# Output projection by attention head with accumulating scatters, and the feed-forward input turned inside the down product

## The chip, the cores and the metric

The kernel runs on one core of a Trainium2 chip. The metric is the device time of one execution in microseconds (us). The profiled execution is one such run, traced by the hardware profiler, and rows of the trace are quoted with line numbers of the kernel before.

## The reference

One transformer block with adaptive layer norm, for x of shape 4 x 2048 x 512 (B, L, D), 16 heads of 32 columns, so 64 pairs of batch and head. Only the 409 queries of largest norm are attended in each pair; all other rows of the attention output are zero before the output projection. The feed-forward part quantises its inputs in blocks of 16 to a four-bit grid.

```python
out_sel = einsum("bul,bld->bud", softmax(Q_sel K^T / sqrt(32)), V)      # 409 rows per head
out_full[bh, top_idx] = out_sel                                        # zeros elsewhere
attn = out_full.reshape(B, L, 512) @ Wo.T + bo
x = x + ga * attn
h = layernorm(x) * (1 + cb) + sb
ffn = fp4(silu(fp4(h) @ Wg.T) * (fp4(h) @ Wu.T)) @ Wd.T                # hidden width 1408
x = x + gb * ffn
```

## The kernel before

The program has four parts in a row, on in-order engines whose instruction order is written by hand: queries, keys and values (to about 643 us), `attend` (to about 1570 us) and `feed_forward` (to the end). The names below are the names of functions in the code; a name with an index, such as `down(t-2)`, is the call for that tile or head.

`attend` goes through 64 heads, one a slot. A slot has eight steps k. At each step TensorE computes `scores` (L1614: two matmuls of 410 columns), ScalarE takes the exponential (L1517), and at odd steps TensorE weighs the values of two earlier steps (`weigh`, L1625, eight matmuls). Even steps hold the odds and ends of other heads: `turn_queries` (L1562), the products whose maxima VectorE reduces (`scores_for_max`, L1576 and L1580), `gather_last` (L1592), `rows` (L1601), `turn_output` (L1636). ScalarE also copies `take_queries` (L1507), `take_top` (L1512) and `take_output` (L1523). VectorE divides by the row sums (L1440 to L1447). GpSimd adds the value bias and writes each head's 409 rows of 32 floats to `o_d` by four indirect scatters (L1373), and fetches later heads' queries by four indirect gathers (L455). `o_d` was filled with zeros first.

`feed_forward` goes through 64 tiles of 128 tokens, one a slot t, three tiles deep. TensorE does in a slot: `turn_x(t)` (L2146, turns the quantised input), `turn_hidden(t-2)` (L2170), `attention_out(t+1)` (L2137 to L2139: 12 matmuls of 512 columns, the output projection), `gate_up(t)` (L2158 to L2160: 72 matmuls in three groups), `turn_a(t+2)` (L2131) inside it, and `down(t-2)` (L2180 to L2182: 33 matmuls in chunks of 12, 12 and 9). VectorE splits turned tiles into high and low halves (`low_of_x` L1872, `low_of_a` L1877, `low_of_hidden` L1925), takes products (`take_attention` L1885, `take_down` L1933), computes moments (L1890, L1892), normalises (L1896), multiplies gate and up (`hidden` L1919), and quantises twice: `quantise_h` for the 512-wide input and `hidden_units`, `hidden_add` and `hidden_take` for the 1408-wide hidden tile. Each quantisation is a chain: largest magnitude of a block (L1782), scale (L1785), reciprocal (L1787), multiply (L1789), mask of exponent bits (L1796), magic number (L1798), add (L1800), subtract (L1804). GpSimd does `result(t-3)` (L2044, gb times the product, plus x), `residual` (L2013 multiplies by ga, L2017 adds x), `modulate` (L2021 to L2027, with the reciprocal root and the products with cb and sb), `scale_hidden` (L2038) and `scale_h` (L2032). ScalarE does the high halves (L2084, L2078, L2096) and the silu (L2090). Loads are issued by SP, in order.

Of the kernel before, what the change touches and what calls it, by code (L numbers as in the profile page):

```python
# [5 lines left out]
ALU = mybir.AluOpType  # L6
# [477 lines left out]
def keys_values(nc, keep, io, scratch, con, proj, h_hi, h_lo, early, ahead):  # L484
# [32 lines left out]
    with ExitStack() as stack:  # L517
# [5 lines left out]
        zeros = m.sb("zeros", [P, D], F32)  # L523
# [50 lines left out]
        bias_loaded, ones_set, zeros_set = keep.sem("bias_loaded"), keep.sem("ones_set"), keep.sem("zeros_set")  # L574
# [80 lines left out]
        with nc.Block() as block:  # L655
            @block.sync
            def _(sp):
# [72 lines left out]
                sp.wait_ge(zeros_set, 1)  # L730
# [5 lines left out]
                for s in range(BLOCKS):  # L736
# [16 lines left out]
                    if 1 <= s < 1 + PER_B:  # L753
                        sp.dma_start(o_blocks[s - 1], zeros[:, :].unsqueeze(1).to_broadcast([P, TB, D]))\
# [53 lines left out]
            def _(ve):  # L808
# [422 lines left out]
def attend(nc, keep, scratch, con, ffn, early, ahead, shared, banks, then):  # L1231
# [13 lines left out]
    ROWS_AT = 6  # L1245
    CHUNKS_AT = {0: ((1, 3), (1, 4)), 2: ((1, 5), (1, 6)), 4: ((2, 0),), 6: ((2, 1), (2, 2))}
    with ExitStack() as stack:
# [9 lines left out]
        zeros = shared[:, at_o + QT * P:at_o + QT * P + D]  # L1257
# [17 lines left out]
        o_biased, o_stored = keep.sem("o_biased"), keep.sems("o_stored", 2)  # L1275
# [3 lines left out]
        o_rows = scratch["o"].rearrange("b l (h r) -> (b l h) r", r=HD)  # L1279
# [24 lines left out]
        with nc.Block() as block:  # L1304
            @block.sync
            def _(sp):

                f_front, f_run = then["sync"](sp, o_divided, o_stored)

                def load_k_max(h, u):  # L1310
# [13 lines left out]
                def load_weights(k):  # L1324
                    part, w = divmod(k, 3)
                    if w < 2:
                        sp.dma_start(ffn["gu"][part][w][:, :, :], scratch["gu"][part, w]).then_inc(con["f_in"], 16)
# [997 lines left out]
```

## Time and profile before

| | |
|---|---|
| runs before, us | 3253.91, 3257.5, 3257.19; median 3257.19 |
| profiled execution, us | 3259.14, with a span of 3257.3 |
| TensorE busy | 3149.7 us, 97% of the span |
| VectorE, ScalarE, GpSimd busy | 2546.4, 1141.7, 1563.6 us |
| attend, one head | 14.33 us |
| feed-forward, one tile | 26.04 us |

The profiled execution's own time lies 1.84 us above its span. Busy shares are averages over the whole program; the two long stages differ in what limits them, so the argument goes stage by stage.

### The profile page before, as it was taken

How to read it: one execution, taken by the hardware profiler on the slowest of the kernel's cores; microseconds unless marked ns; L12 is line 12 of the kernel's file. 1: busy time of each engine (PE TensorE's matmuls, PEld its weight loads, DVE VectorE, ACT ScalarE, POOL GpSimd, SP SyncE). 2: the span in 40 equal slices, each digit the busy share in tenths (PEclk: the TensorE clock that was granted, in tenths of full speed). 3: DMA queues.
4: the chain of work that ended last, by engine and by line, in shares of the span. 5: the costliest groups of instructions: out<-in, count | busy, mean ns of one | idle time of the engine just before them, and what ended most of it. 6: DMA issues, size and time to landing. Idle time of an engine off the chain costs nothing.

```text
span 3257.3 us, 49640 instructions
## 1 busy us (share of the span) xinstructions
PE 3149.7 (97%) x16552; PEld 1459.4 (45%) x16552; DVE 2546.4 (78%) x3750; ACT 1141.7 (35%) x1588; POOL 1563.6 (48%) x1420
## 2 busy tenths in 40 slices
PE   7999999799999999999999999999999999999998
PEld 3543454333333333333455555555555555555554
DVE  4658976566666666666799999988999899889995
ACT  6863333366666666665211111111111111111111
POOL 3432214356666666663544444444444444444442
PEclk9999999899999999999999999999999999999999
DMA  6858849854333333324100001101000001010000
GB/s 237 281 176 247 220 140 247 208 175 142 85 104 106 86 116 93 86 77 123 45 30 30 29 30 32 32 29 32 29 29 29 30 31 32 29 32 29 29 20 17
DMA packets 238230, 290.81 MB, mean 89 GB/s; under 512 B 94648, under 2 KB 150328, under 8 KB 237384
## 3 DMA queue, kind: packets, MB, share of 16 engines
q1 hardware_dynamic: 221768, 283.07, 29.3%
q0 software_dynamic: 16384, 6.76, 1.0%
q8 instruction: 42, 0.69, 0.1%
q14 instruction: 36, 0.29, 0.0%
HBM read 169.36 MB, written 111.70 MB: 86 GB/s over the span
## 4 chain that ended last, share of the span: by engine, by line
PE 74%; ACT 2%; DVE 2%; issue 1%; POOL 1%; DMA 0%; SPq 0%; ACTq 0%; POOLq 0%; DVEq 0%
PE bank L1625 12%; PE pair L2158 9%; PE pair L2160 9%; PE pair L2159 9%; PE pair L1614 7%; PE pair L1576 5%; PE bank L2182 4%; PE bank L2181 4%; PE bank L2180 4%; ACT shared L1517 2%; PE pair L2137 2%; PE pair L2138 2%; PE pair L2139 2%; PE bank L2170 1%; PE pair L2170 1%
## 5 line engine op out<-in xcount | busy, mean ns | idle before, releaser
L1412 DVE TENSOR_REDUCE top<-pair 128x1 f32<-128x1024 f32 x378 | 451.0, 1221 | 221.3 <-PE pair L1576 221.3
L1517 ACT ACTIVATE shared<-pair,p_bias 128x820 f32<-128x820 f32 x512 | 483.3, 944 | 375.4 <-PE pair L1614 375.2
L2158 PE MATMUL pair<-gu,xT_hi 128*128 128x512 f16 (+1 forms) x1536 | 555.0, 361 | 4.1 <-DVE bridge L1919 2.2
L2160 PE MATMUL pair<-gu,xT_lo 128*128 128x512 f16 (+1 forms) x1536 | 555.0, 361 | 0.0
L2159 PE MATMUL pair<-gu,xT_hi 128*128 128x512 f16 (+1 forms) x1536 | 555.0, 361 | 0.0
L1625 PE MATMUL bank<-shared,bridge 128*33 128x410 f32 x2048 | 404.5, 516 | 0.0
L1614 PE MATMUL pair<-q_exp,bridge 98*128 98x410 f16 x1024 | 268.1, 344 | 26.0 <-ACT shared L1517 25.4
L455 POOL DMA_INDIRECT q_sel<-q_d,chosen x256 | 246.6, 963 | 96.4 <-issue 80.5
L1373 POOL DMA_INDIRECT o_d<-o_rows,chosen x256 | 250.1, 977 | 81.5 <-issue 64.2
L2180 PE MATMUL bank<-dn,bridge 128*128 128x512 f16 x704 | 267.9, 380 | 0.0
L2181 PE MATMUL bank<-dn,bridge 128*128 128x512 f16 x704 | 267.8, 380 | 0.0
L2182 PE MATMUL bank<-dn,bridge 128*128 128x512 f16 x704 | 267.6, 380 | 0.0
L2090 ACT ACTIVATE silu<-pair 128x512 f32<-128x512 f32 (+1 forms) x128 | 69.6, 544 | 509.0 <-PE pair L2160 509.0
L1576 PE MATMUL pair<-bridge,q_max 96*128 96x512 f16 x756 | 209.4, 386 | 17.9 <-DVEq L1458 14.8
L2160 PEld LDWEIGHTS pair<-gu,xT_lo 128*128 128x128 f16 x1536 | 150.3, 98 | 153.9
L2158 PEld LDWEIGHTS pair<-gu,xT_hi 128*128 128x128 f16 x1536 | 150.3, 98 | 140.6 <-issue 3.5
L2159 PEld LDWEIGHTS pair<-gu,xT_hi 128*128 128x128 f16 x1536 | 150.3, 98 | 137.2
L2021 POOL TENSOR_SCALAR f_rstd<-f_mv 128x1 f32<-128x1 f32 x64 | 87.0, 1359 | 219.5 <-DVE f_mv L1892 219.5
L2084 ACT ACTIVATE xT_hi<-pair 128x512 f16<-128x512 f32 x64 | 38.2, 597 | 437.6 <-PE pair L2146 437.6
L1625 PEld LDWEIGHTS bank<-shared,bridge 128*33 128x33 f32 x2048 | 98.0, 110 | 204.5 <-issue 204.2
L1614 PEld LDWEIGHTS pair<-q_exp,bridge 98*128 98x128 f16 x1024 | 64.3, 97 | 264.5 <-ACT shared L1517 232.3
L2038 POOL TENSOR_TENSOR bridge<-bridge,q_scale 128x1408 f32<-128x1408 f32 x64 | 165.6, 2588 | 24.2 <-DVE bridge L1804 24.2
(270 smaller groups left out, 6007.1 us busy)
## 6 DMA issues: line engine op xcount, KB each, us to landing
bridge<-k_d SPq DMA_DIRECT2D x384, 128.0 KB
v_d<-v SPq DMA_DIRECT2D x16, 1056.0 KB, 9.7
bridge<-v_d SPq DMA_DIRECT2D x64, 264.0 KB, 2.7
x<-in_x SPq DMA_DIRECT2D x16, 1024.0 KB, 8.5
q_d<-q SPq DMA_DIRECT2D x16, 1024.0 KB, 4.3
a_in<-o_d SPq DMA_DIRECT2D x64, 256.0 KB, 2.6
f_x<-in_x SPq DMA_DIRECT2D x64, 256.0 KB, 2.6
out<-shared SPq DMA_DIRECT2D x64, 256.0 KB, 2.0
```

The source lines that it names most:

```text
L1373: pool.indirect_dma_start(o_rows, bass.IndirectOffsetOnAxis(ap=con["chosen"][0:n, t, h:h + 1], axis=0), o_rows_of[u][0:n, t, :], None).the ...
L1412: ve.tensor_reduce(top[:, t, half:half + 1], ps[:, :, :].rearrange("p a n -> p (a n)"), AX.X, ALU.max, negate=True).then_inc(max_done, 1)
L1517: act.activation(p32[k % PB][:, :, :], ps_exp[:, :, 0:NQ], ACT.Exp, bias=con["p_bias"][:, 0:1], scale=scale).then_inc(p_done, 1)
L1576: last = pe.matmul(ps[:, s, :], q_max[u][:, t * P:(t + 1) * P], k_max[u][:, at:at + 512], start=True, stop=True)
L1614: last = pe.matmul(ps_exp[:, s, 0:NQ], k_exp[u][:, at:at + P], q_exp[u][:, :], start=True, stop=True)
L1625: last = pe.matmul(ps_out[at:at + VCOLS, 0:NQ], v_tok[u][:, t, :], p32[k % PB][:, s, :], start=k == 0, stop=k == STEPS - 1)
L2158: pe.matmul(o, xT_hi[:, c, :], w_hi[:, c, c0:c0 + n], start=c == 0, stop=False)
L2159: pe.matmul(o, xT_hi[:, c, :], w_lo[:, c, c0:c0 + n], start=False, stop=False)
L2160: last = pe.matmul(o, xT_lo[:, c, :], w_hi[:, c, c0:c0 + n], start=False, stop=c == KC - 1)
L2180: pe.matmul(ps_d[:, :], hT_hi[:, c, :], w_hi[:, c, :], start=c == 0, stop=False)
L2181: pe.matmul(ps_d[:, :], hT_hi[:, c, :], w_lo[:, c, :], start=False, stop=False)
L2182: last = pe.matmul(ps_d[:, :], hT_lo[:, c, :], w_hi[:, c, :], start=False, stop=c == FC - 1)
```

## The change

**In `attend`** each head is projected on its own. After the division VectorE adds the value bias (from a small `bv_head` loaded by SP), and splits the rows into halves of 16 bits (`o_split`: three more VectorE operations). `turn_back` (four small matmuls, at step 2) turns them, VectorE copies them out (`take_back`), and four `project` matmuls (96 rows of contraction, 512 columns) multiply them by that head's part of the output weights, which SP loads for each head (`load_wo`, three DMAs). They stand at the odd steps, directly behind `scores` and ahead of `weigh`. ScalarE copies each product to `o_tile` (`take_rows`, four a head), and GpSimd scatters rows of 512 floats with addition into `o_d`, by token, one head strictly after the other's landing. `o_d` is filled with `bo` rather than zeros. `turn_queries` moves behind the first product of its step. `o_tile` lies in the memory of the down weights, so these are loaded only when all scatters have landed, in SP's queue ahead of the load of x for tile 3.

**In `feed_forward`** `turn_a`, `attention_out`, `high_of_a`, `low_of_a` and `take_attention` are gone; `residual` multiplies the loaded tile directly. `turn_x(t+1)` stands inside `down(t-2)`, behind its first chunk of 12 matmuls, and `low_of_x(t+1)` inside `hidden_units(t)`. The magic-number operation of the hidden tile moves to ScalarE (`magic`), the hidden add and subtract take its maximum along, and the scale operation (L1785) becomes a scalar-tensor-tensor operation that reads the lower bound 1e-12 from a tile `least` in SBUF. `last` (the seam between the stages) interleaves the projections of heads 61 to 63 and their scatters with the first tile.

```diff
+    PROJECT_AT = {5: (-2, 0, False), 7: (-2, 1, True), 1: (-3, 2, True), 3: (-3, 3, False)}
...
                     for t in range(QT):
                         n = rows_of(t, TOP)
-                        pool.indirect_dma_start(o_rows, bass.IndirectOffsetOnAxis(ap=con["chosen"][0:n, t, h:h + 1], axis=0),
-                                                o_rows_of[u][0:n, t, :], None).then_inc(o_stored[u], 16)
+                        pool.wait_ge(o_taken, h * QT + t + 1)
+                        if t == 0:
+                            for k in range(QT):
+                                need(pool, o_stored[k], 16 * h)
...
+                        pool.indirect_dma_start(o_rows, bass.IndirectOffsetOnAxis(ap=token[0:n, t, h:h + 1], axis=0),
+                                                o_tile[h % 2][t][0:n, :], None, compute_op=ALU.add).then_inc(o_stored[t], 16)
...
+                def take_rows(h, u, t, bank):
+                    n = rows_of(t, TOP)
+                    act.wait_ge(o_proj, h * QT + t + 1)
+                    need(act, o_stored[t], h * 16 - 16)
+                    act.activation(o_tile[u][t][0:n, :], bank[0:n, :], ACT.Copy, scale=1.0 / (W_UP * O_UP)).then_inc(o_taken, 1)
...
+                def project(h, u, t, bank, loaded, taken):
...
+                    pe.matmul(bank[0:n, :], oT[u][:, t * P:t * P + n], wo_head[u][:, :], start=True, stop=True).then_inc(o_proj, 1)
+
+                def project_in_turn(i, u, k):
...
+                        if k == 1 and has(i, 2):
+                            pe.wait_ge(qsel_done, i + 3)
+                        if k == 7 and has(i, 1):
+                            pe.wait_ge(rows_done, i + 2)
...
                         elif k > 1 and k % 2 == 1:
-                            for c in (k - 3, k - 2):
-                                weigh(i, u, c, in_turn(i, u, 0))
...
+                            project_in_turn(i, u, k)
+                            weigh(i, u, k - 3, in_turn(i, u, 0))
+                            weigh(i, u, k - 2, in_turn(i, u, 0))
...
                 sp.wait_ge(divided, BH)
                 load_vector(5, "gb")
...
+                for k in range(QT):
+                    sp.wait_ge(stored[k], 16 * BH)
+                for part in range(2):
+                    sp.dma_start(ffn["dn"][part][:, :, :], scratch["dn"][part]).then_inc(con["f_in"], 16)
...
-        ve.tensor_scalar(sc[:, :], am[:, :], 1.0 / 6.0, 1e-12, ALU.mult, ALU.max).then_inc(step, 1)
+        ve.scalar_tensor_tensor(out=sc[:, :], in0=am[:, :], scalar=1.0 / 6.0, in1=least[:, 0:nb], op0=ALU.mult,
+                                op1=ALU.max).then_inc(step, 1)
...
         def residual(t, t4, b):
-            hold(pool, y_done, t + 1, pool_held)
-            pool.tensor_tensor(y[:, :], y[:, :], vec["ga"][:, b, :], ALU.mult).then_inc(ga_done, 1)
+            pool.wait_ge(fa_in[t4 % 2], in_turn(t, t4))
+            if has(t, -1):
+                hold(pool, x2_done, t, pool_held)
+            pool.tensor_tensor(y[:, :], a_in[t4 % 2][:, :], vec["ga"][:, b, :], ALU.mult).then_inc(ga_done, 1)
...
-        def down(t):
+        def down(t, turn=None):
             need(pe, z_done, t)
...
             for k, (c0, n) in enumerate(T2_CHUNKS):
+                if k == 1 and turn is not None:
+                    turn_x(turn)
                 pe.wait_ge(t_lo, turn2_at(t, k) + 1)
...
-                down(t - 2)
+                down(t - 2, t + 1 if has(t, 1) else None)
```

Three places show what moves. On TensorE in the loop of `attend`, the rows of steps 3 and 4 were these, where L1614 is `scores`, L1625 `weigh`, L1592 `gather_last` and L1576 `scores_for_max`:

```order
L1614 MATMUL pair<-q_exp,bridge 128x410 x2
L1625 MATMUL bank<-shared,bridge 33x410 x4
L1614 MATMUL pair<-q_exp,bridge 128x410 x2
L1592 MATMUL bank<-by_group,same_row 32x4
L1576 MATMUL pair<-bridge,q_max 128x512 x2
```

They are now, with `scores` at L1671, `project` at L1714, `weigh` at L1682 and `turn_back` at L1704; these rows run from step 1 to step 4:

```order
L1714 MATMUL bank<-wo_head,oT 128x512
L1682 MATMUL bank<-shared,bridge 33x410 x4
L1671 MATMUL pair<-q_exp,bridge 128x410 x2
L1631 MATMUL pair<-bridge,q_max 128x512 x2
L1635 MATMUL pair<-bridge,q_max 26x512 x4
L1704 MATMUL bank<-ident,o_split 96x128 x3
L1704 MATMUL bank<-ident,o_split 96x26
L1671 MATMUL pair<-q_exp,bridge 128x410 x2
L1714 MATMUL pair<-wo_head,oT 25x512
L1682 MATMUL bank<-shared,bridge 33x410 x4
L1671 MATMUL pair<-q_exp,bridge 128x410 x2
```

A `project` now stands between `scores` and the `weigh` of each odd step, and `turn_back` at the end of step 2.

On TensorE in the feed-forward loop, `turn_x` (L2146) stood behind the last matmul of `down` (L2182), and `turn_hidden` (L2170) and `attention_out` (L2137 on) came after it:

```order
L2180 MATMUL bank<-dn,bridge 128x512
L2181 MATMUL bank<-dn,bridge 128x512
L2182 MATMUL bank<-dn,bridge 128x512
L2146 MATMUL pair<-ident,q_xq 128x128 x4
L2170 MATMUL bank<-ident,bridge 128x128 x4
L2137 MATMUL pair<-wo_hi,aT_hi 128x512
```

Now `turn_x` (L2221) of the next tile stands behind 12 of the 33 matmuls of `down` (L2259 to L2261), with 21 of them behind it:

```order
L2259 MATMUL bank<-dn,bridge 128x512
L2260 MATMUL bank<-dn,bridge 128x512
L2261 MATMUL bank<-dn,bridge 128x512
L2221 MATMUL pair<-ident,q_xq 128x128 x4
L2259 MATMUL bank<-dn,bridge 128x512
L2260 MATMUL bank<-dn,bridge 128x512
```

On VectorE, the end of a slot's quantisation of the hidden tile stood like this, with the scale at L1785, `take_down` at L1933 and `low_of_x` at L1872 behind it:

```order
L1782 TENSOR_REDUCE q_amax<-bridge 128x88
L1785 TENSOR_SCALAR q_scale<-q_amax 128x88
L1787 RECIPROCAL q_inv<-q_scale 128x88
L1789 SCALAR_TENSOR_TENSOR bridge<-bridge,q_inv 128x1408
L1933 SCALAR_TENSOR_TENSOR bridge<-bank,shared 128x512
L1872 TENSOR_TENSOR xT_lo<-pair,xT_hi 128x512
```

Now the scale (L1885) reads `f_least` beside the maxima, `low_of_x` (L1974) stands inside the chain, the mask (L2001) directly behind it, and `take_down` (L2030) after both:

```order
L1885 SCALAR_TENSOR_TENSOR q_scale<-q_amax,f_least 128x88
L1888 RECIPROCAL q_inv<-q_scale 128x88
L1974 TENSOR_TENSOR xT_lo<-pair,xT_hi 128x512
L1892 SCALAR_TENSOR_TENSOR bridge<-bridge,q_inv 128x1408
L2001 TENSOR_SCALAR bridge<-bridge 128x1408
L2030 SCALAR_TENSOR_TENSOR bridge<-bank,shared 128x512
```

## Rows read from the trace of the kernel before

**Rows 1.** Stretch, length, busy PE PEld DVE ACT POOL, PEclk, DMA share, GB/s

```profile
700.00:1500.00 800.00, 779.71 (x4359) 265.88 (x4358) 545.28 (x950) 494.52 (x616) 498.84 (x611) 1.00 0.37 104
1700.00:3200.00 1500.00, 1500.00 (x7833) 785.85 (x7832) 1350.89 (x1673) 242.91 (x458) 713.90 (x519) 1.00 0.09 29
```
**Rows 2.** TensorE in one head of attend: start us, us, operation

```profile
1001.01 0.51 PE L1614 MATMUL pair<-q_exp,bridge 98*128 98x410 f16 x2
1001.46 1.57 PE L1625 MATMUL bank<-shared,bridge 128*33 128x410 f32 x8
1002.96 0.52 PE L1614 MATMUL pair<-q_exp,bridge 98*128 98x410 f16 x2
1015.34 0.51 PE L1614 MATMUL pair<-q_exp,bridge 98*128 98x410 f16 x2
```
**Rows 3.** ScalarE in the same head

```profile
1000.86 0.50 ACT L1512 ACTIVATE q_exp<-bank 2x410 f16<-2x410 f32 x1
1004.44 0.50 ACT L1507 ACTIVATE q_max<-bank 96x410 f16<-96x410 f32 x1
```
**Rows 4.** Costliest groups: busy us, mean ns, idle before and its releaser

```profile
L1373 POOL DMA_INDIRECT o_d<-o_rows,chosen x256 | 250.1, 977 | 81.5 <-issue 64.2
L1614 PEld LDWEIGHTS pair<-q_exp,bridge 98*128 98x128 f16 x1024 | 64.3, 97 | 264.5 <-ACT shared L1517 232.3
```
**Rows 5.** TensorE in one feed-forward tile

```profile
2307.09 0.38 PE L2180 MATMUL bank<-dn,bridge 128*128 128x512 f16 x1
2314.22 0.60 PE L2146 MATMUL pair<-ident,q_xq 128*128 128x128 f32 x4
2340.26 0.60 PE L2146 MATMUL pair<-ident,q_xq 128*128 128x128 f32 x4
```
**Rows 6.** VectorE in the same tile

```profile
2315.68 0.68 DVE L1933 SCALAR_TENSOR_TENSOR bridge<-bank,shared 128x512 f32<-128x512 f32 x1
2322.90 1.63 DVE L1800 TENSOR_TENSOR bridge<-bridge 128x1408 f32<-128x1408 f32 x1
2327.79 0.55 DVE L1896 TENSOR_SCALAR f_h<-shared,f_mv,f_rstd 128x512 f32<-128x512 f32 x1 [0.77 <-POOL f_rstd L2023]
2331.41 0.69 DVE L1782 TENSOR_REDUCE q_amax<-f_h 128x32 f32<-128x512 f32 x1 [0.49 <-POOL f_h L2027]
2332.13 1.83 DVE L1785 TENSOR_SCALAR q_scale<-q_amax 128x32 f32<-128x32 f32 x1
2334.38 0.69 DVE L1789 SCALAR_TENSOR_TENSOR q_xn<-f_h,q_inv 128x512 f32<-128x512 f32 x1
```
**Rows 7.** GpSimd in the same tile

```profile
2316.54 1.27 POOL L2044 TENSOR_TENSOR shared<-shared,bridge 128x512 f32<-128x512 f32 x1 [4.30 <-DVE bridge L1933]
2320.48 1.64 POOL L2017 TENSOR_TENSOR shared<-f_x,bridge 128x512 f32<-128x512 f32 x1 [0.24 <-POOL bridge L2013]
2330.11 1.27 POOL L2027 TENSOR_TENSOR f_h<-f_h,vec_sb 128x512 f32<-128x512 f32 x1 [0.25 <-POOL f_h L2025]
2331.33 2.59 POOL L2038 TENSOR_TENSOR bridge<-bridge,q_scale 128x1408 f32<-128x1408 f32 x1
2337.62 1.06 POOL L2032 TENSOR_TENSOR q_xq<-q_xn,q_scale 128x512 f32<-128x512 f32 x1 [3.70 <-DVE q_xn L1804]
```
**Rows 8.** GpSimd and VectorE at one place near the seam

```profile
1564.13 1.27 POOL L2017 TENSOR_TENSOR x<-f_x,bridge 128x512 f32<-128x512 f32 x1
1564.51 1.43 DVE L1789 SCALAR_TENSOR_TENSOR q_xn<-f_h,q_inv 128x512 f32<-128x512 f32 x1
```
**Rows 9.** Busy by stretch around stalls of TensorE; columns as in the first group

```profile
1526.00:1529.00 3.00, 0.43 (x4) 0.14 (x2) 0.49 (x3) 0.94 (x1) 0.00 (x0) 0.98 0.70 170
1529.00:1535.00 6.00, 5.90 (x18) 1.84 (x18) 2.19 (x5) 0.94 (x1) 1.87 (x3) 0.50 0.03 11
1590.90:1592.90 2.00, 0.19 (x2) 0.00 (x0) 2.00 (x4) 0.82 (x2) 1.82 (x2) 1.00 0.60 232
```
**Rows 10.** DMA issues: out and in, engine, count, KB each, us to landing

```profile
dn<-dn_d SPq DMA_DIRECT2D x2, 1408.0 KB, 7.4
```

More of the change, by code:

```diff
@@ L1308, in _, with load_wo @@
                 f_front, f_run = then["sync"](sp, o_divided, o_stored)
+                def load_wo(h):
+                    need(sp, o_proj, (h - 1) * QT)
+                    c, at = h % H // QT, h % QT * HD
+                    for k, part in enumerate((0, 0, 1)):
+                        sp.dma_start(wo_head[h % 2][k * HD:(k + 1) * HD, :], wo[part][at:at + HD, c, :]).then_inc(wo_in[h % 2], 16)
                 def load_k_max(h, u):
@@ L1571, in scores_for_max @@
                     need(pe, max_done, h * CH + c - 1)
+                    if c == 1 and (not isinstance(h, int) or h >= 4):
+                        pe.wait_ge(o_taken, (h - 4) * QT + 1)
                     ps = ps_max[(u + c) % 2]
@@ L1776, in has, with block_units @@
         return not isinstance(t, int) or 0 <= t + d < NT
-    def block_units(ve, t, n, src, am, sc, inv, xn, step, free):
+    def block_units(ve, t, n, src, am, sc, inv, xn, step, free, sign=1.0, between=None):
         nb = n // BLK
@@ L1856, in run @@
             load_a(2, 2)
[L1857 removed]
+            drive(sp, slot, last)
             for u in range(2):
@@ L2000, in run @@
             drive(ve, slot, last)
-        return low_of_a, take_attention, moments, normalise, quantise_h, low_of_x, run
+        return hidden, moments, normalise, quantise_h, low_of_x, run
     def gpsimd(pool):
@@ L2097, in high_of_hidden, with magic @@
                            ACT.Copy, scale=H_UP).then_inc(t_hi, 1)
+        def magic(t):
+            act.wait_ge(q2_step, t * QS + 5)
+            act.activation(mg2[:, :], mg2[:, :], ACT.Copy, scale=ROUND).then_inc(q2_step, 1)
         def slot(t, t4, b1, b2, b_z):
-            if not at(t, 0):
-                high_of_x(t)
+            if at(t, 0):
+                return
+            high_of_x(t)
+            if not at(t, 1):
+                magic(t - 1)
             if has(t, -2):
@@ L2105, in slot @@
             gate(t, 0)
+            if at(t, 1):
+                magic(0)
             if has(t, -2):
@@ L2108, in slot @@
             gate(t, 1)
-            if at(t, 0):
-                high_of_a(3)
-            elif has(t, 2) and not at(t, 1):
-                high_of_a(t + 2)
             gate(t, 2)
         def last():
+            magic(NT - 1)
             for t in (NT - 2, NT - 1):
@@ L2186, in slot @@
             if at(t, 0):
-                attention_out(2)
-                gate_up(0, 1)
-                turn_a(3, 3)
-                gate_up(0, 2)
                 return
-            turn_x(t)
+            if at(t, 1) or at(t, 2):
+                turn_x(t)
             if at(t, 1):
@@ L2223, in run @@
             drive(pe, slot, last)
-        return turn_a, attention_out, turn_x, gate_up, run
-    return {"sync": sync, "vector": vector, "gpsimd": gpsimd, "scalar": scalar, "tensor": tensor}
+        return turn_x, gate_up, run
+    return {"wo": proj[3], "sync": sync, "vector": vector, "gpsimd": gpsimd, "scalar": scalar, "tensor": tensor}
 def build(nc, io):
```

325 lines of the change are left out of this document (179 added, 146 removed).

## The prediction

> **What bounds the kernel now.** I read the busy times by stage first, then the timeline of one head and of one tile, engine by engine. In both long stages TensorE is what the others wait on: in `attend` it is busy 779.71 of 800 us, in the feed-forward stage all of 1500, at the full granted clock of 1.00 (2.4 GHz) [rows 1]. The next engine there is VectorE with 1351 of 1500.
>
> In `attend` a head takes 14.33 us (1001.01 to 1015.34), and an odd step 1.95 us (1001.01 to 1002.96) [rows 2]; the four odd steps are 7.80, so an even step is (14.33 - 7.80)/4 = 1.63. In an odd step the eight `weigh` matmuls follow `scores` without a gap: TensorE sets its length, and whatever is put in comes on top. In an even step TensorE waits for the exponential, the releaser of most of `scores`' idle time (232 us) [rows 4]: there small matmuls are free.
>
> In the feed-forward stage a tile takes 26.04 us from `turn_x` to `turn_x` (2314.22 to 2340.26), and 33 matmuls of 512 columns take 7.13 (2307.09 to 2314.22), 0.216 each [rows 5].
>
> **Attend, costs.** Four `project` matmuls a head at odd steps: 4 x 0.216 = 0.86 us. `turn_back` stands at an even step, in the wait for the exponential: 0.05, where it would be some 0.45 without that cover. A project in the shared bank waits for ScalarE's copy out of it. At step 7 `take_top` ends at 1001.36, `weigh` starts at 1001.46 [rows 2, 3]: no wait, or a tenth. At step 1 `take_queries` ends at 1004.94 [rows 3], just ahead of its `weigh` too, but `turn_queries` moves behind two matmuls of 512 columns, so the copy ends up to 0.43 later. I take 0.3 for the two waits (0 to 0.6). What is queued behind a waiting project is `weigh`, which only makes the step longer. Sum 1.21 a head, times 61.5 heads (246 of 256 projects lie in slots): +74 us; bounds 0.86 and 2.0 (should every exponential be late behind `take_rows` as well), +53 to +123. The three new VectorE operations and ScalarE's four copies of some 0.6 (0.50 for 410 columns [rows 3]) fit beside: the two are busy 68% and 62% of the stage [rows 1]. GpSimd loses the bias addition and keeps four scatters of 977 ns [rows 4].
>
> **Feed-forward, the removed work.** TensorE loses 12 x 0.216 + 0.43 = 3.0 us a tile, so alone it would need 23.0 us. 60 tiles of that would be -180 us. I don't expect it, because the change ties a ring: `turn_x(t+1)` stands in `down`, ahead of 21 of its matmuls, whose product `result` needs; `residual` of the tile after next follows `result` on GpSimd's queue; and from it runs the whole chain to the next `turn_x`. Its length from rows, `turn_x` starting at 0:
>
> - `turn_x` 0.43, 21 matmuls 4.54, the last one's tail 0.17, release 0.13 (estimate), `take_down` 0.68: 5.95 [rows 5, 6]
> - 0.18 to `result`, 1.27 (2316.36 to 2316.54, then to 2317.81): 7.40 [rows 6, 7]
> - `residual`: 1.27 as `result`, 0.24, and 1.27 for the second (it took 1.64 where VectorE disturbed it): 10.18 [rows 7]
> - `hidden_add`, 1.63 [rows 6], becomes ready at about 8 and holds the memory port that VectorE and GpSimd share. It can push the second part of `residual` back by 0 to 1.6; I take 1.0: 11.2
> - moments, `hidden_take` and the reciprocal root: in the trace the add ends at 2324.53, `normalise` starts at 2327.79, 3.3: 14.5 [rows 6]
> - `normalise` to the end of `modulate`: 2327.79 to 2331.38, 3.6: 18.1 [rows 6, 7]
> - `quantise_h`: 2331.41 to the start of `scale_h` at 2337.62, 6.2: 24.3 [rows 6, 7]
> - `scale_h` 1.06 and a release of 0.07: 25.5 [rows 7]
>
> So 25.5 instead of 26.04: 60 x -0.54 = -32 us (24.5 to 26.1 with the add's two bounds, -92 to +4). TensorE then idles some 2.5 us a tile, in front of `turn_x`.
>
> In that ring 1.65 us are one wait. The scale of 128x32 takes 1.83 us where it overlaps `scale_hidden`, and ends with it (2333.96 against 2333.92) [rows 6, 7]. The change gives it a second input from SBUF. The nearest row for such a form is the multiply with two SBUF inputs: at 1564.51 it took 1.43 instead of 0.69, ending 0.54 after the GpSimd product that ran from 1564.13 to 1565.40 [rows 6, 8]. It was held until that product was over. So I leave the wait in; without it the ring would be 23.9.
>
> The Trainium skill speaks of this in two ways. Advanced Engine Details and Errata (VectorE Performance Modes, Mode Summary) names only VectorE's two-port modes as interfering with GpSimd; by that the new form would run free, for a sum of 3209. GPSIMD Engine Reference (1. Specifications) also names instructions with two SBUF inputs; by that it stays held, for 3308. The held multiply above agrees with the latter.
>
> The magic operation on ScalarE runs while TensorE is in `down`, and ScalarE is 16% busy there [rows 1].
>
> **The seam.** Scatters of heads 60 and 61 (four issues of 0.98 and gaps, about 5 us each [rows 4]) stand on GpSimd ahead of `residual(2)`; and the down weights, two loads of 7.4 us [rows 10], come after the last scatter and ahead of the load for tile 3. Part of this lies under `gate_up`. I take +12 us, between 0 and 21 (5, 2 x 7.4, and by its size 1.3 for the load, nothing hidden).
>
> Near 1526 us TensorE stalled and the granted clock then was 0.50 (1.2 GHz) for 6 us [rows 9]. The down weights no longer load in `attend`, and heads last longer, so that this may go: -3, between -6 and 0.
>
> **Sum.** 3259.1 (the profiled execution's own time) + 74 - 32 + 12 - 3 = 3310. That execution lies 2 us above the median, so **3308 us**, some 1.6% slower. Less than 0.2%, 6.5 us, a measurement here can't tell from no change.
>
> **Rivals.**
>
> *The scale operation is not held (faster).* Place: L1885 beside `scale_hidden`. The ring shrinks by 1.65: 3308 - 60 x 1.65 = 3209 us. For it: the changed form. Against it: the held multiply of the same form. It decides the sign when the ring falls under 26.04 - 83/60 = 24.7 us, 83 being what `attend` and the seam add. Chance 0.27, with any other shortening of that size.
>
> *The clock falls in each pause.* A pause of 2.5 us a tile lies between the pause of 1.8 us that left the clock at 1.00 (1590.9 to 1592.9) and that of about 2.6 us behind which it was 0.50 for 6 us [rows 9]. Half speed for 6 us costs up to 3 us, all in the ring, since the 21 matmuls follow the pause. In half the tiles: 3308 + 30 x 3 = 3398; in all, 3488. Chance 0.18.
>
> *The scatters bound `attend`.* A head's scatter must land before the next one's starts: 409 rows of 2 KB, 0.84 MB, read and written. At the rate of the plain 1.4 MB loads (7.4 us) [rows 10] that is 4.4 us, beside 5 of issue, in a head of 15.5. It decides when landing takes over 10 us beyond the issue, more than twice that rate. At 20 us a head it would add 4.5 x 61 = 275: 3580. Chance 0.05.
>
> *The parts cancel.* Projects without waits save 21 of the 74, an add that holds nothing brings another 60; half of both, and a seam at 2, give 3308 - 40 - 10 = 3258, within 0.2% of before. Chance 0.08.
>
> The forecast itself gets 0.42, with a range of its own of 3275 to 3345 (ring 25.0 to 26.1, head 1.0 to 1.5). The whole range, 3195 to 3410, leaves out the tail of the faster case (0.06), the scatters, and the clock falling in most tiles (0.09 more). Faster 0.28, same 0.07, slower 0.65.
>
> **What would show it.** After the change: a head of 15.5 us, with `weigh` later in odd steps; feed-forward tiles of 25.5 us, with TensorE idle some 2.5 us in front of `turn_x`, released by `scale_h`; the scale still 1.8 us long beside `scale_hidden`; a granted clock of 1.00 in between. A short scale, a tile under 24.7, or a clock under 0.95 in the feed-forward stage would prove the forecast wrong, each pointing at its rival; so would GpSimd waiting for landed scatters in `attend`.

## The result, and the profile after

The changed kernel takes 3412.19 us (median of 8 runs, 3408.60 to 3415.45) against 3256.68 for the kernel before (8 runs, 3253.66 to 3259.06): a ratio of 1.0477, 95% interval 1.0466 to 1.0489. The profiled execution has a span of 3407.4 us, 150.1 more than before. The forecast was 3308.

The busy times by stage, in the columns of [rows 1], of the kernel after:

```profile
700.00:1500.00 800.00, 799.53 (x4465) 284.05 (x4465) 575.62 (x1087) 559.30 (x779) 571.48 (x520) 1.00 0.74 155
1800.00:2400.00 600.00, 547.88 (x2646) 273.67 (x2645) 457.78 (x574) 112.97 (x177) 290.25 (x198) 0.94 0.10 29
```

In `attend` TensorE is now busy without a hole, at the full clock. In the feed-forward stage it is busy 548 of 600 us, and the granted clock is 0.94 on average; before, it was busy throughout, at 1.00.

Where the 150 us lie: the first `gate_up` of tile 0 starts at 1637.78 (before: 1572.87), +64.9 up to there. From it to the first `gate_up` of tile 3 it takes 85.3 us (1723.05 - 1637.78) instead of 68.0 (1640.90 - 1572.87), +17.2. From there to the end it takes 1684.4 instead of 1616.4, +68.0. The forecast had +71, +12 and -32.

**Attend.** TensorE in one head of the kernel after, start us and us, to be held against [rows 2]; L1671 is `scores`, L1714 `project`, L1682 `weigh`:

```profile
1001.67 0.52 PE L1671 MATMUL pair<-q_exp,bridge 98*128 98x410 f16 x2
1002.13 0.39 PE L1714 MATMUL pair<-wo_head,oT 96*25 96x512 f16 x1
1002.44 1.57 PE L1682 MATMUL bank<-shared,bridge 128*33 128x410 f32 x8
1003.95 0.52 PE L1671 MATMUL pair<-q_exp,bridge 98*128 98x410 f16 x2
...
1017.09 0.52 PE L1671 MATMUL pair<-q_exp,bridge 98*128 98x410 f16 x2
```

The odd step takes 2.28 us (1001.67 to 1003.95; the next three 2.17, 2.22 and 2.22) where it took 1.95, and a head 15.42 (1001.67 to 1017.09) where it took 14.33: +1.09. The even steps are what they were, 6.53 in sum, with `turn_back` in them.

**Feed-forward.** `turn_x` of two tiles, the earlier of them and the matmul of `down` behind it, and the row of the later:

```profile
2312.70 0.65 PE L2221 MATMUL pair<-ident,q_xq 128*128 128x128 f32 x4 [2.09 <-POOL q_xq L2123]
2313.19 0.57 PE L2259 MATMUL bank<-dn,bridge 128*128 128x512 f16 x1
...
2339.98 0.65 PE L2221 MATMUL pair<-ident,q_xq 128*128 128x128 f32 x4 [2.36 <-POOL q_xq L2123]
```

A tile takes 27.28 us (2312.70 to 2339.98), and TensorE stands for 2.09 and 2.36 us in front of `turn_x`, waiting for `scale_h`. Here are the stretches of the first pause and behind it, with busy times and the granted clock (third column from the right) as in [rows 9]:

```profile
2310.60:2312.60 2.00, 0.01 (x1) 0.00 (x0) 1.93 (x4) 0.00 (x0) 1.06 (x1) 1.00 0.00 0
2312.70:2314.10 1.40, 1.40 (x7) 0.85 (x8) 1.33 (x3) 0.60 (x1) 0.00 (x0) 0.70 0.00 0
2314.10:2316.70 2.60, 2.60 (x8) 0.94 (x7) 2.56 (x4) 0.00 (x0) 0.00 (x0) 0.51 0.00 0
2316.80:2318.80 2.00, 2.00 (x11) 0.92 (x10) 0.69 (x1) 1.28 (x1) 0.00 (x0) 1.00 0.00 0
```

The clock is still 1.00 in the pause, and falls to the lower level of 0.50 (1.2 GHz) within the first microsecond or so behind it; some 3 us later it is back. In these 3 us TensorE does the first of the 21 matmuls of `down` that stand behind `turn_x`. All 21 take 6.22 us, from 2313.19 to 2319.41 (the first `turn_hidden`), where 21 x 0.216 = 4.54 would do.

VectorE and GpSimd in the same tile follow, in the order of the ring (L2030 `take_down`, L2135 `result`, L2005 `hidden_add`, L2108 the second part of `residual`, L1985 `normalise`, L2118 the end of `modulate`, L2129 `scale_hidden`, L1885 the scale, L2123 `scale_h`):

```profile
2319.61 0.69 DVE L2030 SCALAR_TENSOR_TENSOR bridge<-bank,shared 128x512 f32<-128x512 f32 x1 [2.12 <-PE bank L2261]
...
2321.88 2.56 DVE L2005 SCALAR_TENSOR_TENSOR bridge<-bridge 128x1408 f32<-128x1408 f32 x1
...
2328.95 0.55 DVE L1985 TENSOR_SCALAR f_h<-shared,f_mv,f_rstd 128x512 f32<-128x512 f32 x1 [0.77 <-POOL f_rstd L2114]
...
2333.28 1.84 DVE L1885 SCALAR_TENSOR_TENSOR q_scale<-q_amax,f_least 128x32 f32<-128x32 f32 x1
...
2320.47 1.26 POOL L2135 TENSOR_TENSOR shared<-shared,bridge 128x512 f32<-128x512 f32 x1 [7.90 <-DVE bridge L2030]
...
2323.04 2.53 POOL L2108 TENSOR_TENSOR shared<-f_x,bridge 128x512 f32<-128x512 f32 x1
...
2331.26 1.27 POOL L2118 TENSOR_TENSOR f_h<-f_h,vec_sb 128x512 f32<-128x512 f32 x1 [0.25 <-POOL f_h L2116]
2332.49 2.59 POOL L2129 TENSOR_TENSOR bridge<-bridge,q_scale 128x1408 f32<-128x1408 f32 x1
2338.78 1.06 POOL L2123 TENSOR_TENSOR q_xq<-q_xn,q_scale 128x512 f32<-128x512 f32 x1 [3.71 <-DVE q_xn L1907]
```

`hidden_add` and the second part of `residual` overlap, and both are longer (2.56 and 2.53 us, where the add took 1.63 in [rows 6] and a product of this size takes 1.27). The scale takes 1.84 us and ends with `scale_hidden` (2335.12 against 2335.08), as in [rows 6, 7].

The fall does not come behind every such pause. From tile 4 on, the clock went to 0.50 at 58 of the 60 `turn_x`, whose pauses last 1.9 to 2.7 us. At one of the other two, the pause was 2.31 us and the clock stayed at 1.00:

```profile
1823.67 0.65 PE L2221 MATMUL pair<-ident,q_xq 128*128 128x128 f32 x4 [2.31 <-POOL q_xq L2123]
...
1849.41 1.11 PE L2221 MATMUL pair<-ident,q_xq 128*128 128x128 f32 x4 [2.50 <-POOL q_xq L2123]
```

```profile
1823.70:1829.00 5.30, 5.30 (x28) 2.85 (x29) 4.65 (x6) 1.11 (x2) 0.00 (x0) 1.00 0.00 0
```

That tile took 25.74 us (1823.67 to 1849.41), 1.5 less than the one at 2312.70.

### The profile page after: what moved, and what is told of

It is laid out like the page before. It is cut to its first block, busy times and chain, and to the rows that moved or that the text cites. A ratio compares the mean times of both kernels' runs of the same rounds, so it can differ in the third digit from the quotient of the medians.

```text
span 3407.4 us, 50101 instructions
## 1 busy us (share of the span) xinstructions
PE 3162.7 (93%) x16040; PEld 1422.7 (42%) x16040; DVE 2456.5 (72%) x3815; ACT 1321.2 (39%) x1844; POOL 1739.4 (51%) x1357
## 4 chain that ended last, share of the span: by engine, by line
PE 43%; POOL 14%; DVE 14%; issue 8%; DMA 1%; ACT 1%; POOLq 1%; SPq 0%; DVEq 0%; ACTq 0%
PE bank L1682 11%; PE pair L1671 6%; PE pair L1631 5%; DVE q_scale L1885 3%; PE bank L2259 3%; PE bank L2260 3%; PE bank L2261 3%; POOL shared L2108 2%; POOL bridge L2104 2%; POOL f_rstd L2112 2%; PE pair L2235 2%; POOL q_xq L2123 2%; PE pair L2233 2%; PE pair L2234 2%; POOL f_h L2116 2%
## 5 line engine op out<-in xcount | busy, mean ns | idle before, releaser
L2233 PE MATMUL pair<-gu,xT_hi 128*128 128x512 f16 (+1 forms) x1536 | 556.4, 362 | 7.0 <-DVE xT_lo L1974 4.9
L1394 POOL DMA_INDIRECT o_d<-dn,token x256 | 400.1, 1563 | 231.0 <-ACT dn L1564 149.8
L1682 PE MATMUL bank<-shared,bridge 128*33 128x410 f32 x2048 | 404.6, 516 | 0.0
L2259 PE MATMUL bank<-dn,bridge 128*128 128x512 f16 x704 | 306.6, 436 | 0.0
L2260 PE MATMUL bank<-dn,bridge 128*128 128x512 f16 x704 | 305.1, 433 | 0.0
L2261 PE MATMUL bank<-dn,bridge 128*128 128x512 f16 x704 | 303.1, 431 | 0.0
L1671 PE MATMUL pair<-q_exp,bridge 98*128 98x410 f16 x1024 | 268.1, 344 | 5.6 <-ACT shared L1552 5.1
L1631 PE MATMUL pair<-bridge,q_max 96*128 96x512 f16 x756 | 219.6, 386 | 17.7 <-DVEq L1493 14.8
L2233 PEld LDWEIGHTS pair<-gu,xT_hi 128*128 128x128 f16 x1536 | 150.5, 98 | 150.8 <-DVE xT_lo L1974 4.8
L2123 POOL TENSOR_TENSOR q_xq<-q_xn,q_scale 128x512 f32<-128x512 f32 x64 | 68.2, 1065 | 238.2 <-DVE q_xn L1907 238.2
L2221 PE MATMUL pair<-ident,q_xq 128*128 128x128 f32 x256 | 46.8, 311 | 148.5 <-POOL q_xq L2123 148.5
L1682 PEld LDWEIGHTS bank<-shared,bridge 128*33 128x33 f32 x2048 | 98.1, 110 | 184.7 <-issue 183.5
L2186 ACT ACTIVATE bridge<-bridge 128x1408 f32<-128x1408 f32 x64 | 88.1, 1377 | 223.0 <-DVE bridge L2001 223.0
L2129 POOL TENSOR_TENSOR bridge<-bridge,q_scale 128x1408 f32<-128x1408 f32 x64 | 166.3, 2599 | 11.3 <-DVE bridge L2010 6.9
```

The costliest lines, as they stand in the source:

```text
L1394: pool.indirect_dma_start(o_rows, bass.IndirectOffsetOnAxis(ap=token[0:n, t, h:h + 1], axis=0), o_tile[h % 2][t][0:n, :], None, compute_op ...
L1631: last = pe.matmul(ps[:, s, :], q_max[u][:, t * P:(t + 1) * P], k_max[u][:, at:at + 512], start=True, stop=True)
L1671: last = pe.matmul(ps_exp[:, s, 0:NQ], k_exp[u][:, at:at + P], q_exp[u][:, :], start=True, stop=True)
L1682: last = pe.matmul(ps_out[at:at + VCOLS, 0:NQ], v_tok[u][:, t, :], p32[k % PB][:, s, :], start=k == 0, stop=k == STEPS - 1)
L2233: pe.matmul(o, xT_hi[:, c, :], w_hi[:, c, c0:c0 + n], start=c == 0, stop=False)
L2259: pe.matmul(ps_d[:, :], hT_hi[:, c, :], w_hi[:, c, :], start=c == 0, stop=False)
```

## Experiments

All ratios are to the kernel before, run on the same chip beside each experiment (medians of 3257.9 to 3258.5 us).

**fill10 and fill5: work in the pause.** Matmuls are added ahead of `turn_x`. The products go to a bank that nobody reads. fill10 has ten of them, fill5 five.

```diff
                 if k == 1 and turn is not None:
+                    for _ in range(10):
+                        pe.matmul(warm[:, :], hT_hi[:, 0, :], ffn["dn"][0][:, 0, :], start=True, stop=True)
                     turn_x(turn)
```

> The changed kernel with ten more matmuls of 512 columns (2.16 us at full speed) in down, between its first chunk and turn_x, into a bank that nobody reads: work for TensorE in the pause, of no use to the output. Theory of the pause: the 21 matmuls behind turn_x are slow because TensorE paused some 2.2 us before them; with the pause filled the granted clock stays at 1.00, the ring is the 25.5 to 25.6 us of the prediction, and 60 tiles lose 1.6 each: about 3315 us. Rival: the ring is 27.2 us for a reason outside TensorE (the magic operation on ScalarE, the shared port), and the low clock is only its mark: then the tile stays at 27.2 and the time at 3412, or rises.

> As fill10 with five more matmuls instead of ten (1.08 us), so that about half of the pause in front of turn_x is left. If a pause of 1.1 to 1.5 us leaves the clock at 1.00, the ring is 25.6 us again and the time that of fill10, 3307 within 8. If the clock falls for any pause of more than a fraction of a microsecond, 21 matmuls are slow again and the time is near 3400.

fill10 took 3307.41 us (ratio 1.0155, 1.0138 to 1.0171), fill5 3306.33 (1.0144, 1.0128 to 1.0160): 99 to 106 us less than the changed kernel (3406 to 3412, see x_ahead below), for more work. Stage and `turn_x` in fill10, then `turn_x` in fill5:

```profile
2000.00:2600.00 600.00, 596.11 (x3054) 302.87 (x3053) 481.49 (x609) 117.68 (x189) 312.34 (x215) 1.00 0.09 31
```

```profile
2019.13 0.65 PE L2221 MATMUL pair<-ident,q_xq 128*128 128x128 f32 x4
...
2044.86 0.65 PE L2221 MATMUL pair<-ident,q_xq 128*128 128x128 f32 x4 [0.34 <-POOL q_xq L2123]
```

```profile
2301.89 0.65 PE L2221 MATMUL pair<-ident,q_xq 128*128 128x128 f32 x4 [1.28 <-POOL q_xq L2123]
...
2327.42 0.65 PE L2221 MATMUL pair<-ident,q_xq 128*128 128x128 f32 x4 [1.22 <-POOL q_xq L2123]
```

The clock is 1.00 in both, and the tile 25.5 to 25.7 us (25.54 in the mean of 57 tiles of either). In fill5 a pause of 1.0 to 1.4 us is left in front of `turn_x`, and that doesn't lower the clock. So the long pause was the cause of the slow matmuls, though it did not lead to them every time (1823.67 above), and the slow matmuls of all that the ring was longer than forecast. Once the clock is kept, the forecast holds term by term: fill10 is at +63 us up to the first `gate_up` of tile 0, +15 from there to tile 3 and -32 from there to the end, for +71, +12 and -32.

**turn_k2: less of `down` in the ring.**

```diff
-                if k == 1 and turn is not None:
+                if k == 2 and turn is not None:
```

> The changed kernel with turn_x behind the second chunk of down, so that 9 and not 21 matmuls stand between turn_x and the end of down. Theory of the ring: it loses 12 x 0.216 = 2.6 us, 25.55 to 22.95, which is TensorE's own work (23.0); the pause goes, the clock stays at 1.00, a tile takes 23.0 to 23.5 and the time is about 3412 - 60 x 3.9 = 3180 us. Rival: the ring through result and residual isn't what turn_x waits for, but the chain from gate_up's second group through silu and quantise_h, or low_of_x behind turn_x is late for gate_up with only 9 matmuls between: tiles of 25 or more, 3290 us or more.

It took 3272.34 us (1.0044, 1.0029 to 1.0058), between the two. VectorE and `turn_x` in its trace, of one tile to the next:

```profile
2012.67 0.69 DVE L1907 TENSOR_TENSOR q_xn<-q_xn,q_magic 128x512 f32<-128x512 f32 x1
...
2013.87 1.62 DVE L1882 TENSOR_REDUCE q_amax<-bridge 128x88 f32<-128x1408 f32 x1
...
2016.97 1.61 DVE L1892 SCALAR_TENSOR_TENSOR bridge<-bridge,q_inv 128x1408 f32<-128x1408 f32 x1
2018.62 0.89 DVE L2001 TENSOR_SCALAR bridge<-bridge 128x1408 int32<-128x1408 int32 x1
2019.42 0.68 DVE L2030 SCALAR_TENSOR_TENSOR bridge<-bank,shared 128x512 f32<-128x512 f32 x1
...
2014.72 0.65 PE L2221 MATMUL pair<-ident,q_xq 128*128 128x128 f32 x4 [0.36 <-POOL q_xq L2123]
...
2039.73 0.65 PE L2221 MATMUL pair<-ident,q_xq 128*128 128x128 f32 x4 [0.48 <-POOL q_xq L2123]
```

The ring did get 9 matmuls in place of 21, the pause fell to 0.4 us and the clock is 1.00, but a tile takes 25.0 us and not 23.2. Another path had closed the ring at nearly the same length: from the last operation of `quantise_h` (2012.67) VectorE works without a gap through the third hidden product, the 1408-wide maximum, the multiply and the mask up to `take_down` (2019.42), which stands behind them in its queue, although its product was ready by about 2017.4 (2014.72 + 0.43 + 9 x 0.216 + 0.3, the prediction's estimate for the tail and the release). The expectation counted one ring, where there were two. TensorE's idle time moved with it: it waits 1.2 us a tile in front of the third group of `gate_up` (L2233, at 2030.01) for VectorE's `hidden` (L2016), which stands in the queue behind `normalise`. The rival's tile of 25 us came out, but not by either of the two causes that it named.

**scale_swap and scale_form: the scale beside `scale_hidden`.**

The first piece is scale_swap's, the second scale_form's.

```diff
             if has(t, -1):
-                scale_hidden(t - 1)
-            if has(t, 1):
-                scale_h(t + 1)
+            if has(t, 1):
+                scale_h(t + 1)
+            if has(t, -1):
+                scale_hidden(t - 1)
```

```diff
-        ve.scalar_tensor_tensor(out=sc[:, :], in0=am[:, :], scalar=1.0 / 6.0, in1=least[:, 0:nb], op0=ALU.mult,
-                                op1=ALU.max).then_inc(step, 1)
+        ve.tensor_scalar(sc[:, :], am[:, :], 1.0 / 6.0, 1e-12, ALU.mult, ALU.max).then_inc(step, 1)
```

> The changed kernel with scale_h ahead of scale_hidden on GpSimd's queue, so that nothing runs there while VectorE does the 128x32 scale. Theory of the shared port: the scale falls from 1.84 to 0.2 us, the ring from 25.55 to 23.9, TensorE's pause to about 0.9, and with so short a pause the clock stays at 1.00: tiles of 23.9 to 24.5, about 3412 - 60 x 3.0 = 3232 us. Rival: the scale's length has nothing to do with GpSimd's product: it stays 1.84 and the tile 27.2, 3412 us, or more, as scale_hidden now comes later.

> The changed kernel with the scale operation in its old form (one input from SBUF, the lower bound as a constant). Theory that both forms are held until GpSimd's product ends: 1.8 us in either, 3412 us within 4. Rival: the form with two inputs is held less or more than the old one: up to 1 us a tile, 3352 or 3472.

scale_form took 3404.26 us (1.0449, 1.0432 to 1.0466), and its scale 1.83 us: the same as in the changed kernel (which a later run put at 3406, see below). scale_swap took 3275.68 (1.0055, 1.0039 to 1.0072). Its VectorE and GpSimd, with `scale_h` at L2123 and `scale_hidden` at L2129:

```profile
2003.84 0.19 DVE L1885 SCALAR_TENSOR_TENSOR q_scale<-q_amax,f_least 128x32 f32<-128x32 f32 x1
...
2011.41 0.25 DVE L1885 SCALAR_TENSOR_TENSOR q_scale<-q_amax,f_least 128x88 f32<-128x88 f32 x1 [1.77 <-POOL bridge L2129]
...
2007.69 1.06 POOL L2123 TENSOR_TENSOR q_xq<-q_xn,q_scale 128x512 f32<-128x512 f32 x1 [4.61 <-DVE q_xn L1907]
2008.71 2.59 POOL L2129 TENSOR_TENSOR bridge<-bridge,q_scale 128x1408 f32<-128x1408 f32 x1
```

With no product on GpSimd beside it, the same form takes 0.19 us: it was held by GpSimd's product. The old form is held alike: it took 0.18 us in the kernel before at 1578.22, without a GpSimd product beside it, and 1.83 in [rows 6] and in scale_form. But the gain came out smaller than expected, a tile of 25.0 and not 23.9: the scale of the hidden tile now waits 1.77 us for `scale_hidden` (both use the same scales), which lengthens the second path found in turn_k2. The pause, 1.1 to 1.5 us here, left the clock at 1.00. Of the 131 to 137 us that it gains on the changed kernel, about 100 are that, by fill10.

**project_twice: the cost in attend, doubled.**

```diff
+                    pe.matmul(bank[0:n, :], oT[u][:, t * P:t * P + n], wo_head[u][:, :], start=True, stop=True)
                     pe.matmul(bank[0:n, :], oT[u][:, t * P:t * P + n], wo_head[u][:, :], start=True, stop=True).then_inc(o_proj, 1)
```

> The changed kernel with each project matmul issued twice into the same bank (the second writes the same values again): the suspected cost of the part in attend, doubled. Theory of the prediction, that an odd step is set by TensorE and a project comes on top with its own 0.216 us: 246 projects in slots and 10 at the seam, 256 x 0.216 = +55 us on 3412, 3467. Rival: what a project costs there is the wait for ScalarE's copies or the displacement of weigh, and its own time lies in an idle stretch: less than +20, 3432 or below.

It took 3455.99 us (1.0609, 1.0592 to 1.0626), +44 to +50 on the changed kernel's two medians. An odd step in its trace:

```profile
1004.06 0.52 PE L1671 MATMUL pair<-q_exp,bridge 98*128 98x410 f16 x2
1004.51 0.39 PE L1714 MATMUL pair<-wo_head,oT 96*25 96x512 f16 x1
1004.74 0.38 PE L1715 MATMUL pair<-wo_head,oT 96*25 96x512 f16 x1
...
1006.55 0.52 PE L1671 MATMUL pair<-q_exp,bridge 98*128 98x410 f16 x2
```

The step takes 2.49 us (1004.06 to 1006.55), 0.21 more than the same step above, and a head 16.28. So a project costs its own time on TensorE; about 0.05 each is left for waits in the changed kernel (1.09/4 - 0.216). The total is 5 to 11 us short of the 55 expected, and no row here says why.

**x_ahead, twice: the load behind the down weights.**

```diff
-            if has(t, 2):
+            if has(t, 2) and not at(t, 1):
                 load(t + 2, t4 + 2)
+            if at(t, 0):
+                load(3, 3)
```

> The changed kernel with SP's load of x for tile 3 issued ahead of the wait for the last scatter and of the down weights, not behind them. At the seam GpSimd's residual(3) waited 8.3 us for that load. Theory: this wait makes the stalls of 2.1 us (the third group of gate_up(2)) and 2.8 us (turn_x(3)), and they go: 3412 - 5 = 3407. Rival: the stalls there come from the scatters of heads 62 and 63 ahead of scale_h(2), and the load only lies beside them: no change within 2 us.

> The changed kernel itself, unaltered, beside x_ahead on one chip: scale_form and x_ahead both came out 8 us under its first time, 3412, though the trace showed only some 3 to 4 us in either. If that is a difference between calls, it comes out near 3405 to 3408 here; if those two edits are worth 8 us, at 3412 again.

> x_ahead once more, beside the unaltered changed kernel on one chip. If the load for tile 3 costs what the trace shows at turn_x(3), it is 3 us under after_again; if the 8 us are real, 8 under it; if the load was only beside other waits, equal to it.

x_ahead took 3404.66 us (1.0449, 1.0434 to 1.0464), which looked like 8 us gained. The unaltered changed kernel then took 3406.43 (1.0454, 1.0440 to 1.0469), and x_ahead beside it 3407.93 (1.0458, 1.0444 to 1.0472): no gain. The changed kernel's own two medians differ by some 6 us, so neither scale_form nor x_ahead shows a difference. In the trace of x_ahead `turn_x(3)` still waits 2.77 us, for 2.78 before. From the first `gate_up` of tile 0 to that of tile 3 it takes 82.0 us, against 82.9 in scale_form, whose seam is unaltered, and 84.6 and 85.3 in the changed kernel's two traces, so at most 1 to 3 us lie there. The 17 us of the seam show in TensorE's rows of the changed kernel:

```profile
1658.86 0.61 PE L1714 MATMUL pair<-wo_head,oT 96*128 96x512 f16 x1 [3.11 <-ACT dn L1564]
...
1667.33 0.61 PE L2233 MATMUL pair<-gu,xT_hi 128*128 128x512 f16 x1 [4.43 <-DVE xT_lo L1974]
...
1689.53 1.12 PE L2221 MATMUL pair<-ident,q_xq 128*128 128x128 f32 x4 [5.70 <-POOL q_xq L2123]
...
1717.15 0.66 PE L2221 MATMUL pair<-ident,q_xq 128*128 128x128 f32 x4 [2.78 <-POOL q_xq L2123]
```

The projects of head 63 wait for ScalarE's copies, and these waited 1.6 to 2.4 us each for a scatter to land; `gate_up(1)` waits 4.4 us for `low_of_x(1)`, `turn_x(2)` 5.7 us for `scale_h(2)`, which stands on GpSimd behind the scatters of the last two heads, with a wait of 4.4 us for a landing between them. That these waits make the 17 us is read from the rows; no run took a scatter out of the way.

**k2_take, k2_y and best: what the ring can come down to.** Each starts from turn_k2.

The first piece is k2_take's, which moves `take_down`; the second is k2_y's, which moves `result`. best has both, the edit of x_ahead, and the third piece.

```diff
-            hidden_units(t, (lambda: low_of_x(t + 1)) if has(t, 1) else None)
-            if has(t, -2):
-                take_down(t - 2, b_z)
+            def between():
+                if has(t, 1):
+                    low_of_x(t + 1)
+                if has(t, -2):
+                    take_down(t - 2, b_z)
+
+            hidden_units(t, between)
```

```diff
-        def residual(t, t4, b):
+        def residual(t, t4, b, between=None):
...
             pool.tensor_tensor(y[:, :], a_in[t4 % 2][:, :], vec["ga"][:, b, :], ALU.mult).then_inc(ga_done, 1)
+            if between is not None:
+                between()
...
-            if has(t, -3):
-                result(t - 3, t4 + 1)
+            def between():
+                if has(t, -3):
+                    result(t - 3, t4 + 1)
...
-                residual(t + 1, t4 + 1, b1)
+                residual(t + 1, t4 + 1, b1, between)
                 modulate(t + 1, b1)
+            else:
+                between()
```

```diff
-            if not at(t, 1):
-                magic(t - 1)
             if has(t, -2):
                 high_of_hidden(t - 2, 0)
                 high_of_hidden(t - 2, 1)
+            if not at(t, 1):
+                magic(t - 1)
...
-            if has(t, -1):
-                hidden_add(t - 1)
             if has(t, 1):
                 moments(t + 1, t4 + 1)
-            if has(t, -1):
-                hidden_take(t - 1)
-            if has(t, 1):
                 normalise(t + 1, t4 + 1)
+            if has(t, -1):
+                hidden_add(t - 1)
             hidden(t, 0)
-            if has(t, -2):
-                low_of_hidden(t - 2, 2)
+            if has(t, -1):
+                hidden_take(t - 1)
             hidden(t, 1)
+            if has(t, -2):
+                low_of_hidden(t - 2, 2)
```

> turn_x behind the second chunk of down, and in VectorE's order take_down moved from behind the mask of the hidden tile to right behind low_of_x. Theory from turn_k2's trace: there the ring no longer runs through TensorE but through VectorE's queue, from quantise_h over the third hidden product, the 1408-wide maximum, reciprocal, low_of_x, multiply and mask to take_down; moving take_down takes some 2 us out of it, and hidden_add no longer meets the second part of residual: tiles of 23.0 to 23.6, near TensorE's own 23.0, about 3272 - 60 x 1.7 = 3170 us. Rival: the later multiply and mask push hidden_add and hidden_take back, and the ring closes through them: no gain, 3272 or more.

k2_take took 3322.48 us (1.0193, 1.0177 to 1.0210), 50 more than turn_k2: the rival was right. Its trace shows ScalarE's `magic` (L2190), and VectorE's mask (L2001), first `low_of_hidden` (L2022) and moments (L1979):

```profile
2004.65 1.38 ACT L2190 ACTIVATE bridge<-bridge 128x1408 f32<-128x1408 f32 x1 [5.57 <-DVE bridge L2001]
...
2002.77 1.84 DVE L2001 TENSOR_SCALAR bridge<-bridge 128x1408 int32<-128x1408 int32 x1
2006.54 0.69 DVE L2022 SCALAR_TENSOR_TENSOR bridge<-bank,bridge 128x512 f16<-128x512 f32 x1 [1.93 <-ACT bridge L2185]
...
2009.28 0.69 DVE L1979 BATCH_NORM_STATS2 f_stats<-shared 128x6 f32<-128x512 f32 x1
```

The mask, now later and held by `result` (1.84 us), makes `magic` late, `magic` stands on ScalarE ahead of the high halves, and VectorE waits 1.93 us for these, with `hidden_add` and the moments queued behind. That is read from the rows.

> turn_x behind the second chunk of down, and on GpSimd the first product of residual (which needs nothing of result) ahead of result. Theory: in the trace of turn_k2 the ring runs from take_down through result, both parts of residual, modulate and quantise_h and back over VectorE; the move takes 1.27 us of result's and residual's queue out of it: tiles of 23.7 to 24.2 instead of 25.0, about 3272 - 60 x 1.1 = 3206 us. Rival: what holds the second part of residual is hidden_add on the shared port, which starts at the same time as before: no gain, 3272.

> All the moves together: turn_x behind the second chunk of down; residual's first product ahead of result; take_down right behind low_of_x; ScalarE's magic behind the first two high_of_hidden, so that a later mask does not hold these up; on VectorE moments and normalise ahead of hidden_add, and the first hidden product between hidden_add and hidden_take; and SP's load of x for tile 3 ahead of the down weights. Theory: no ring is longer than TensorE's own 23.0 us, tiles of 23.1 to 23.7, some 25.0 - 23.4 = 1.6 us under turn_k2: 3272 - 96 - 7 = 3169 us, 2.7% under the kernel before. Rival: the shared port between VectorE and GpSimd is too full (9 and 11 us of held time a tile), and operations that no longer wait collide elsewhere: tiles of 24.5 or more, 3235 us or above.

k2_y took 3220.06 us (0.9885, 0.9870 to 0.9900), with a tile of 24.0, and best 3180.19 (0.9763, 0.9750 to 0.9776). Its stage and two tiles:

```profile
2000.00:2600.00 600.00, 596.01 (x3079) 305.85 (x3078) 549.30 (x670) 131.63 (x205) 377.24 (x231) 1.00 0.11 34
```

```profile
2016.67 0.65 PE L2232 MATMUL pair<-ident,q_xq 128*128 128x128 f32 x4 [0.25 <-POOL q_xq L2130]
...
2039.97 0.65 PE L2232 MATMUL pair<-ident,q_xq 128*128 128x128 f32 x4
```

A tile takes 23.3 us (2016.67 to 2039.97), TensorE is busy 596 of 600 at a clock of 1.00. The version beats both kernels, by 2.4% the one before. Of the 3 us a tile that the change removes from TensorE in this stage, 2.7 come out as time (26.04 - 23.3), now that the rings through the other engines are hardly longer than TensorE's own 23.0 us. Of its moves on top of turn_k2 only two were run by themselves: that of `result` gained 52 us, that of `take_down` lost 50. What each of the rest is worth isn't shown.

## Why the prediction was right or wrong

**The step that failed** is the choice of the likeliest case: the forecast left the granted clock at 1.00 through a pause of 2.5 us in front of each `turn_x`, and gave the clock's fall in each pause a chance of 0.18 as a rival. It fell in nearly all, 58 of 60: the mean of 0.94 over the stage is 27.2 x 0.06 = 1.6 us lost in each tile, at half speed for 3.3 us. So the 21 matmuls, put at 4.54 us, took 6.22. The row that should have weighed more was in [rows 9]: a pause of about 2.6 us with 0.50 behind it, nearer to 2.5 than the 1.8 without. The length alone could not have settled it, since pauses of 2.31 and 2.78 us in the changed kernel left the clock at 1.00. The rival named the right mechanism at the wrong price: 6 us at half speed and 3 us a fall, where they are 3.3 and 1.65. That its case of half the tiles, 90 us and 3398, lies near the measured 96 (58 x 1.65) and 3412 is luck: twice the falls at about half the price.

**The ring, item by item**, from `turn_x` at 0, forecast and then measured from 2312.70: `take_down` ends at 5.95, 7.60; `result` at 7.40, 9.03; `residual` at 11.2, 12.87; `normalise` starts at 14.5, 16.25; `modulate` ends at 18.1, 19.83; `scale_h` starts at 24.3, 26.08; the next `turn_x` 25.5, 27.28. All of the difference arises in the first item, the 21 matmuls, by 1.65; the rest of the ring, 19.6 forecast, measured 19.7. With the clock kept it is 25.5 (fill10, fill5). The forecast's own items add up to 25.4 rather than 25.5 (24.3 + 1.06 + 0.07), so that its -32 should have been -38; the closeness of the two is partly rounding.

**That the removed work doesn't come out as time** was right, and for the reason given: TensorE lost 3 us a tile and waits for a ring instead.

**The scale stays held** was right: 1.84 us. The Trainium skill's GPSIMD Engine Reference (1. Specifications), which names VectorE instructions with two SBUF inputs among those that contend with GpSimd, agrees with the rows of the changed kernel (1.84 us beside the product, 0.19 without); scale_form shows that the old form, with one SBUF input, is held as long. The rival that it runs free fell. Its price of 1.65 was not measured by itself: when the scale is free in scale_swap, the hidden tile's scale waits in its place, and the tile gains 0.5 us on fill10's 25.5.

**Attend**: 1.21 us a head was forecast, 1.09 measured; project_twice shows that the matmuls' own time makes most of it (0.86). The waits were put at 0.3 and are about 0.2. The stage and what lies ahead of it cost +65, for +71.

**The seam**: +12 was forecast and +17 measured, inside the bounds. Of the two causes named, the load behind the down weights was wrong (x_ahead gains nothing that the times show); the scatters ahead of `residual` and `scale_h` remain, read from the rows only.

**The scatters** didn't bound `attend`: heads run at TensorE's pace.

**The stall near 1526 us** did not go: it lies at 1590 now, with 2.44 us of TensorE waiting for a load of keys and the clock at 0.50 behind it. The forecast had -3 for it.

## What to carry to other kernels

Taking work from the busiest engine pays only as far as the next ring: walk from an operation through every queue that it passes (in-order engines make rings of operations that have no data in common) until it comes back to itself, and compare the sum with the engine's own work, before counting the removed work as time. Where a ring leaves a pause on TensorE, look in the trace for pauses of that length and read the clock behind them; if it fell there, count the work right behind the pause at half speed. Here filling the pause with matmuls of no use gave back 99 to 106 us, and shortening the ring gave more. When a ring is shortened, the second longest may be only a little shorter: here the orders on TensorE, VectorE, ScalarE and GpSimd all changed before TensorE was the bound again.

## What the runs showed of the hardware that was not expected

- The granted clock was at 0.50 for about 3.3 us behind pauses of 1.9 to 2.7 us (the changed kernel, 58 of 60 tiles), and stayed at 1.00 behind pauses of 1.0 to 1.4 us (fill5), 1.1 to 1.5 (scale_swap) and, in the kernel before, 1.8. Around 2 us and above either can follow: it also stayed at 1.00 behind 2.31 and 2.78 us in the changed kernel (at 1823.67 and 1717.15) and 2.18 in the kernel before (at 3202.59).
- A scatter with addition of 512-float rows holds GpSimd for longer than a plain one of 32-float rows, though the count of rows is the same: 1563 ns, for 977 in [rows 4]. Whether the addition or the longer rows make it isn't shown. The row is from the costliest groups of the kernel after:

```profile
L1394 POOL DMA_INDIRECT o_d<-dn,token x256 | 400.1, 1563 | 231.0 <-ACT dn L1564 149.8
```
